# Ten gather-and-sum rounds: the last block of 14 tiles dealt out as two blocks of seven

## What was changed

The first 27 blocks of a round stay at 14 tiles. The 28th becomes two blocks of seven tiles each, in which a partition holds seven neighbouring rows instead of 14. All tables of the rounds (keys, flags, weights, indices, matrices for the carry) and the stores follow this split, and a round has 29 blocks. The number of gathers stays at 392 in each round.

```diff
+            LONG = NBR - 1
+            NBK = LONG + 2
+            PAIR = 2 * NBK
+            SPLIT = LONG * TR
+            LAST = TR // 2
+
+            def width(b):
+
+                return TR if b % NBK < LONG else LAST
...
                     @block.sync
...
+                        def load(tile, src, s):
+                            for dst, cut, w in parts(tile):
+                                sp.dma_start(dst, src[cut].rearrange("(b p t) -> p b t", p=P, t=w)).then_inc(s, 16)
...
-                                sp.dma_start(blocks(h_tab[1 - half][0:NP, :], TR)[k], rows[u][:, :, :]).then_inc(s_st[u], 16)
+                                sp.dma_start(rows_at(h_tab[1 - half], b), rows[u][:, 0:width(b), :]).then_inc(s_st[u], 16)
...
                     @block.gpsimd
...
-                                        rsem(pool, s_st[w], 16 * (1 + pr * NBR + half * (NBR // 2)), s_go)
+                                        rsem(pool, s_st[w], 16 * (1 + pr * NBK + half * ((NBK + 1 - w) // 2)), s_go)
                                 rsem(pool, s_mul, pr * PAIR + b + 1, s_go)
                                 gather(pool, h_tab[half][:, :], at(ix[half], k), g[u], s_g[u])
...
                     @block.vector
...
-                                dve.wait_ge(s_g[u], 16 * TR * (pr * NBR + b // 2 + 1))
-                                v.tensor_tensor(by_t(msg[u]), g[u][:, :, :], cols(at(pW, k), D), ALU.mult).then_inc(s_mul, 1)
+                                dve.wait_ge(s_g[u], 16 * (pr * EACH[u] + gathers(b)))
+                                v.tensor_tensor(by_t(msg[u], b), g[u][:, 0:w, :], cols(at(pW, k), D), ALU.mult).then_inc(s_mul, 1)
                                 dve.wait_ge(s_mul, n + 3)
                                 dve.wait_ge(s_fl, n + 1)
-                                v.tensor_tensor_scan(sc[u][:, :], pF[:, 0:TR * D], msg[u][:, :], 0.0, op0=ALU.mult,
+                                v.tensor_tensor_scan(sc[u][:, 0:w * D], pF[:, 0:w * D], msg[u][:, 0:w * D], 0.0, op0=ALU.mult,
                                                      op1=ALU.add).then_inc(s_scan, 1)
...
-                                v.tensor_tensor(rows[u][:, :, :], fx[u][:, 0:TR, :], cols(st[u][:, 4, :], D),
+                                v.tensor_tensor(rows[u][:, 0:w, :], fx[u][:, 0:w, :], cols(st[u][:, 4, 0:w], D),
                                                 ALU.mult).then_inc(s_rows, 1)
```

More of the change, by code:

```diff
@@ L932, in tables_by_destination, with spread_keys @@
             end_phase()
-        def spread_keys(dve, kt, keyr, pR, Am, Fm, row127, s_kr, s_tr, s_am):
+        def spread_keys(dve, firsts, lasts, keyr, pR, Am, Fm, row127, s_kr, s_tr, s_am):
             v = nc.vector
+            n = len(firsts)
             def matrices(b):
@@ L941, in matrices, with edge_keys, turn_keys @@
                 if b > 0:
-                    v.scalar_tensor_tensor(out=Fm[:, b, :], in0=pR[b % 4], scalar=kt[:, b - 1, TR - 1:TR], in1=row127[:, :],
+                    v.scalar_tensor_tensor(out=Fm[:, b, :], in0=pR[b % 4], scalar=lasts[b - 1], in1=row127[:, :],
                                            op0=ALU.is_equal, op1=ALU.mult)
-                v.scalar_tensor_tensor(out=Am[:, b, :], in0=pR[b % 4], scalar=kt[:, b, TR - 1:TR], in1=above[:, :],
+                v.scalar_tensor_tensor(out=Am[:, b, :], in0=pR[b % 4], scalar=lasts[b], in1=above[:, :],
                                        op0=ALU.is_equal, op1=ALU.mult).then_inc(s_am, 1)
-            for b in range(NBR):
+            for b in range(n):
                 ge(dve, s_tr, b - 1)
-                v.tensor_copy(keyr[b % 2][:, :], kt[:, b, 0:1].to_broadcast([P, P])).then_inc(s_kr, 1)
+                v.tensor_copy(keyr[b % 2][:, :], firsts[b].to_broadcast([P, P])).then_inc(s_kr, 1)
                 if b > 0:
                     matrices(b - 1)
[L951 to L956, removed]
+            matrices(n - 1)
+            dve.wait_ge(s_am, n)
+        def edge_keys(kt):
+            return [kt[:, b, 0:1] for b in range(NBR)], [kt[:, b, TR - 1:TR] for b in range(NBR)]
+        def turn_keys(pe, keyr, pR, s_kr, s_tr, s_am, n=NBR):
+            for b in range(n):
                 pe.wait_ge(s_kr, b + 1)
@@ L1052, in _ @@
                         o.restart()
-                        spread_keys(dve, kt, keyr, pR, Am, Fm, row127, s_kr, s_tr, s_am)
+                        spread_keys(dve, *edge_keys(kt), keyr, pR, Am, Fm, row127, s_kr, s_tr, s_am)
                         def join(b):
@@ L2020, in rounds, with first, gathers, rows_at @@
         def rounds():
-            PAIR = 2 * NBR
+            LONG = NBR - 1
[5 more added lines that the diff above has]
+                return TR if b % NBK < LONG else LAST
+            def first(b):
+                k = b % NBK
+                return k * TR if k <= LONG else SPLIT + LAST
+            def gathers(b):
+                return sum(width(k) for k in range(b % 2, b + 1, 2))
+            def rows_at(tab, b):
+                w = width(b)
+                return tab[P * first(b):P * (first(b) + w), :].rearrange("(p t) w -> p t w", t=w)
+            EACH = [gathers(PAIR - 2 + u) for u in range(2)]
             with ExitStack() as c:
@@ L2027, in rounds @@
                 ix = two("ix", [P, CO], I32)
-                kt, sd, wt, hd = [sb(f"round_{nm}", [P, NBR, TR], F32, c) for nm in ("key", "same", "weight", "head")]
-                Am = sb("round_A", [P, NBR, P], F32, c)
-                Fm = sb("round_F", [P, NBR, P], F32, c)
+                kt, sd, wt, hd = [sb(f"round_{nm}", [P, CO], F32, c) for nm in ("key", "same", "weight", "head")]
+                Am = sb("round_A", [P, NBK, P], F32, c)
+                Fm = sb("round_F", [P, NBK, P], F32, c)
                 keyr = two("keyr", [P, P])
@@ L2050, in rounds, with by_t, parts @@
                     "flags_spread", "last_copied", "squared", "normed", "tanh", "rows", "z_weighted", "z_added")]
-                wide = "(b p t) -> p b t"
                 def at(tab, b):
-                    return tab[:, b * TR:(b + 1) * TR]
-                def by_t(tile):
-                    return tile[:, :].rearrange("p (f t) -> p t f", t=TR)
+                    return tab[:, first(b):first(b) + width(b)]
+                def by_t(tile, b):
+                    return tile[:, 0:D * width(b)].rearrange("p (f t) -> p t f", t=width(b))
+                def parts(tile):
+                    return ((tile[:, 0:SPLIT].rearrange("p (b t) -> p b t", t=TR), slice(0, P * SPLIT), TR),
+                            (tile[:, SPLIT:CO].rearrange("p (b t) -> p b t", t=LAST), slice(P * SPLIT, NP), LAST))
                 with nc.Block(no_gpsimd_drain=True) as block:
@@ L2061, in _ @@
                     def _(sp):
-                        sp.dma_start(ix[0].rearrange("p (b t) -> p b t", t=TR), src_d.rearrange(wide, p=P, t=TR)).then_inc(s_ixa, 16)
+                        def load(tile, src, s):
+                            for dst, cut, w in parts(tile):
+                                sp.dma_start(dst, src[cut].rearrange("(b p t) -> p b t", p=P, t=w)).then_inc(s, 16)
+                        load(ix[0], src_d, s_ixa)
                         for tile, src in ((kt, key_sh[0, 1:NP + 1]), (sd, same_d), (wt, wgt_d)):
-                            sp.dma_start(tile[:, :, :], src.rearrange(wide, p=P, t=TR)).then_inc(s_ld, 16)
-                        qt = q_tab.rearrange(wide, p=P, t=TR)
-                        sp.dma_start(ix[1].rearrange("p (b t) -> p b t", t=TR), qt).then_inc(s_ixb, 16)
+                            load(tile, src, s_ld)
+                        load(ix[1], q_tab, s_ixb)
                         for u in range(2):
@@ L2071, in body @@
                             for b in range(PAIR):
[L2072 to L2076, removed]
+                                u, half, k = b % 2, b // NBK, b % NBK
+                                if b == NBK:
+                                    for w in (1, 0):
+                                        sp.wait_ge(s_g[w], 16 * (pr * EACH[w] + gathers(NBK - 1 - w)))
+                                    load(ix[0], q_tab, s_ixa)
                                 sp.wait_ge(s_rows, pr * PAIR + b + 1)
-                                sp.dma_start(blocks(h_tab[1 - half][0:NP, :], TR)[k], rows[u][:, :, :]).then_inc(s_st[u], 16)
+                                sp.dma_start(rows_at(h_tab[1 - half], b), rows[u][:, 0:width(b), :]).then_inc(s_st[u], 16)
                                 if last and half == 1 and k > 0:
@@ L2083, in body @@
                                 sp.wait_ge(s_zadd, (pr + 1) * PAIR)
-                                store_z(NBR - 1)
+                                store_z(NBK - 1)
                         def store_z(k):
-                            sp.dma_start(blocks(z_rows[0:NP, :], TR)[k].rearrange("p t w -> p (t w)"),
-                                         Z[:, k * TR * D:(k + 1) * TR * D]).then_inc(s_zst, 16)
```

(85 more changed lines are left out.)

## The computation

```python
    def _L2_gnn_ref(X, edge_vals, manifold_weights, edge_src, edge_dst):
        ...
        def spmm(H):
            return jax.ops.segment_sum(edge_vals[:, None] * H[edge_src], edge_dst, num_segments=n)
        H = X
        Z = manifold_weights[0] * H
        for l in range(1, L + 1):
            H = spmm(H)
            Hn = jnp.linalg.norm(H, axis=1, keepdims=True)
            H = H / (Hn + EPS) * jnp.tanh(Hn + EPS)
            Z = Z + manifold_weights[l] * H
        return Z
```

## Baseline

| | |
|---|---|
| median of three runs | 12170.47 us (12166.71 to 12178.72) |
| the profiled execution, its own time | 12178.12 us |
| its span in the profile | 12176.3 us |
| busy: VectorE, GpSimd | 8071.4 us (66%), 7717.4 us (63%) |
| busy: TensorE, ScalarE | 4699.5 us (39%), 2558.9 us (21%) |
| the ten rounds, first gather to last | 5606.5 to 10762.5 us |
| gathers in the rounds | 3920, median 944 ns each |

### Its profile

The page is one execution under the profiler, slowest core; times in us unless marked ns, Lnnn a source line. Parts: engine busy times, 40 slices in busy tenths (PEclk is TensorE's granted clock), DMA queues, the critical chain, the costliest instruction groups (busy, mean ns, idle before and its releaser), DMA issues. The chain is left out here.

```text
span 12176.3 us, 99611 instructions
## 1 busy us (share of the span) xinstructions
PE 4699.5 (39%) x20741; PEld 3101.0 (25%) x20741; DVE 8071.4 (66%) x18864; ACT 2558.9 (21%) x5491; POOL 7717.4 (63%) x8043
## 2 busy tenths in 40 slices
PE   6778881688998788773000000000000000000000
PEld 2345441574555655562000000000000000000000
DVE  8887775456774377677666767667676766655548
ACT  0222322122222222232111111111111111111331
POOL 6517771565775277704766767667676776767665
PEclk9998885568998799986555555555555555555555
DMA  2202114343112511063122222222222222333223
GB/s 92 86 19 59 29 27 86 94 91 46 26 26 61 108 25 25 25 157 85 53 49 49 52 49 52 49 49 52 49 52 49 51 49 52 77 91 101 70 81 120
DMA packets 914081, 749.18 MB, mean 62 GB/s; under 512 B 683659, under 2 KB 686860, under 8 KB 913612
## 3 DMA queue, kind: packets, MB, share of 16 engines
q1 hardware_dynamic: 652844, 486.95, 14.0%
q0 software_dynamic: 257152, 259.02, 12.3%
q10 hardware_dynamic: 3744, 0.19, 0.0%
HBM read 391.39 MB, written 354.17 MB: 61 GB/s over the span
## 5 line engine op out<-in xcount | busy, mean ns | idle before, releaser
L313 POOL DMA_INDIRECT round_g<-h_tab,round_ix x3920 | 3698.7, 944 | 1888.7 <-issue 1702.6
L2126 PE MATMUL round_pC<-round_sc,round_A 128*128 128x64 f32 x560 | 184.6, 426 | 4842.5 <-DVE round_sc L2198 4842.5
L1835 PE MATMUL conv_pU<-spl,conv_zT 128*128 128x320 f32 (+2 forms) x4704 | 1541.3, 457 | 52.3 <-DVE conv_cmb L1955 50.2
L2126 PEld LDWEIGHTS round_pC<-round_sc,round_A 128*128 128x128 f32 x560 | 140.1, 311 | 4887.1 <-issue 4887.1
L2195 DVE TENSOR_TENSOR round_msg<-round_g,round_pW 128x896 f32<-128x896 f32 x280 | 471.3, 1683 | 1054.7 <-DMA round_g<-h_tab,round_ix 1054.7
L1835 PEld LDWEIGHTS conv_pU<-spl,conv_zT 128*128 128x128 f32 (+2 forms) x4704 | 826.8, 196 | 463.3 <-issue 247.2
L1792 POOL DMA_INDIRECT mx_n<-conv_rows,conv_nx x784 | 769.0, 981 | 264.3 <-issue 237.7
L427 POOL DMA_INDIRECT r_rows<-m_rr,pos_src x392 | 389.6, 994 | 450.6 <-ACT m_rr L593 330.0
L1785 POOL DMA_INDIRECT conv_g<-y_rows,conv_ix x392 | 390.5, 996 | 409.4 <-DMA conv_ix<-src_d 267.8
L2140 ACT ACTIVATE round_pF<-round_same 128x896 f32<-128x896 f32 x281 | 259.1, 922 | 1847.4 <-DVE round_sc L2198 1835.8
L1879 ACT ACTIVATE conv_zT<-conv_pZ 128x256 f32<-128x256 f32 x784 | 299.3, 382 | 1448.3 <-PE conv_pZ L1825 1448.0
(11 more groups left out here) (375 smaller groups left out, 14188.1 us busy)
## 6 DMA issues: line engine op xcount, KB each, us to landing
h_tab<-round_rows SPq DMA_DIRECT2D x280, 448.0 KB, 2.6
round_g<-h_tab,round_ix POOLq DMA_INDIRECT x3920
mx_n<-bysrc_empty SPq DMA_DIRECT2D x56, 448.0 KB
n_conv_ga<-mx_n SPq DMA_DIRECT2D x56, 448.0 KB, 3.7
pair_sums<-sum_rows SPq DMA_DIRECT2D x28, 896.0 KB, 3.7
sum_g<-r_rows SPq DMA_DIRECT2D x28, 462.0 KB, 3.9
x_rows<-n_net_o SPq DMA_DIRECT2D x28, 455.0 KB, 3.4
xd_rows<-bysrc_gx SPq DMA_DIRECT2D x28, 448.0 KB, 2.5
```

The lines of the kernel that those rows point to most:

```text
L313: pool.indirect_dma_start(out=dst[:, t, :], out_offset=None, in_=table, in_offset=bass.IndirectOffsetOnAxis(ap=idx[:, t:t + 1], axis=0)).t ...
L1835: x = t_.matmul(pU[par].rearrange("p j o -> p (j o)"), zT[par][0:w, k, :], splw[0:w, k, :], start=(k == 0), stop=(k == 2))
```

## Measured

About level: a run takes 0.22% more time than it did.

The changed kernel took 12197.17 us (median of eleven runs, 12188.05 to 12208.69) against 12172.01 us for the kernel before (median of eleven). The ratio is 1.0022 with a 95% interval of 1.0013 to 1.0031, that is 16 to 38 us slower.

The account below looks back on a forecast made before the run. The prediction took GpSimd to set the pace within a round, with the loss only between rounds. At 1.2 us a round, ten rounds add 12 us, giving 12182 us, between 12171 and 12196 us.

Parts of the forecast that it names:

- GpSimd sets the pace within a round: Within a round: GpSimd keeps its 392 gathers; the change moves only the 20.67 us wait between rounds.
- Two blocks of seven need 19.1 to 19.6 us of VectorE instead of 14.44 us: VectorE at a round's end: wide operations halve from 9.78 to 4.89 us, so each block takes 9.55 to 9.8 us.
- The two terms that were to stay: In VectorE's chain for each block: carry wait of 1.35 us and tiny operations of 3.31 us, unchanged at half width.
- VectorE's idle time of 3.54 us ahead of the last block is won: Between the 27th block and the old last block: VectorE starts 3.54 us earlier, and only that idle time is won.
- Half a store may give back up to 0.5 us: Store after a round's last rows, 3.97 us before: storing half as much may save up to 0.5 us.
- 1.2 us a seam: Between rounds: rows end 1.1 to 1.7 us later, half a store gives some back; 1.2 us a round taken.
- Ten rounds at the same price: Over the whole kernel: 1.2 us in each of ten rounds, 12 us in all, giving 12182 us.
- The extra loads cost a microsecond or two once, mostly hidden: At the start of the rounds: extra loads and 29th key matrix cost a microsecond or two once, mostly behind first gathers.
- Its way to a slower time: Between rounds: half-width operations keep 60%, hand-overs grow; block 10.8 us, seam plus 3.6 us, 12206 us; chance of slower 0.14.

## Looking back

### Why the prediction named the right mechanism and too small a size

The main cause is shown: each block of seven repeats the part of VectorE's work that does not shrink with the width, and behind a round's last gather two such chains stand in a row where one stood. The seam, GpSimd's idle time between a round's last gather and the next round's first, rose from 20.40 to 22.52 us, nine times: 19.1 of the 25 us lost. With the two sevens at the head of the round it was 20.49 us. In every block nine tiny operations refine the reciprocal square root of the row norms, in nearly the same time at either width. With them left out, 29 blocks had the shorter seam (16.61 us against 18.04 us with 28); with them done twice, 29 blocks lost 6.09 us a seam, and 62 us in the time.

Point by point, means of nine seams:

1. *GpSimd sets the pace within a round, and the change acts only between rounds.* Right: outside 34 stalls (last section) the gathers kept their 1.248 us from start to start, and the seams carry 19.1 us of the loss.
2. *Two blocks of seven need 19.1 to 19.6 us of VectorE instead of 14.44 us.* This step failed most. They took 20.27 us (10.14 and 10.13) against 14.45 us, 5.8 us more instead of 4.7 to 5.2. The prediction halved the wide operations and added 0.25 us of start costs to a block; it needed 0.58 us. From 896 to 448 elements the product went from 1683 to 952 ns, the scan from 2023 to 1090 ns and the rows from 1092 to 624 ns: 110, 79 and 78 ns above one half. The largest part lies between the carry and the end of the reduction, 3.00 us instead of the halved 2.52 us. There VectorE also waits for ScalarE, whose square went from 912 to 538 ns and whose copy ahead of it takes 223 ns at either width. The two terms that were to stay did: the wait for the carry 1.35 us, the tiny operations 3.25 us instead of 3.31 us. The Trainium skill (VectorE: DVE Perf Modes, "The TRN2 errata — SBUF-src ops pay a fixed extra latency per instruction") gives (N + 151)/0.96 ns for an fp32 `tensor_tensor` add, from measurements at 512 and 2048 elements; an estimate by it is 624 ns for 448 elements and 1091 ns for 896. The trace agrees for the rows operation, a multiplication, with 624 and 1092 ns, and not for the product and the scan.
3. *VectorE's idle time of 3.54 us ahead of the last block is won.* The right term, read from a single seam: the mean over nine seams is 3.03 us (from -0.82 to 2.21 us), and 3.07 us were won.
4. *Half a store may give back up to 0.5 us.* It gave 0.63 us: from the end of the rows to the next gather 3.11 us instead of 3.74 us.
5. *1.2 us a seam.* With the measured terms 5.82 - 3.07 - 0.63 = 2.12 us.
6. *Ten rounds at the same price.* Behind the last round it was 3.0 us: from the start of the last gather to the start of the next stage's first, 40.61 us instead of 37.57 us.
7. *The extra loads cost a microsecond or two once, mostly hidden.* They cost 3.2 us, and nothing hid them: GpSimd's first gather waits for a mark that SyncE raises only behind its ten issues of loads, and it starts 1.2 us after the last of them, as it did behind five. With fifteen loads, in the kernel whose last blocks have ten and four tiles, it came 15.50 us after the first load, again 1.2 us behind the last.

In the traces of the kernel before and the changed kernel the rounds grew by 19.1 + 3.0 + 3.2 us less 3.8 us of shorter gaps between gathers, 21.5 us. The measured loss is 25 us, with an interval of 16 to 38 us that holds this; the rest lies within the scatter. The prediction had 12 us: the mechanism at the seam was right; the sizes of points 2 and 3 failed, above all the price of a block of seven, 10.13 us where the sum had at most 9.8 us, and so did the overlap in point 7 that was to hide the loads. The larger saving at the store (point 4) made the miss smaller. Its way to a slower time, a block of seven at 10.8 us and 12206 us, overstated the block (10.13 us), but 12197 us lies nearer to it than to 12182 us.

The Trainium skill (Perfetto Trace Analysis, "Optimizing Scalar/DVE Operations") says that where VectorE is not saturated but causes bubbles (idle time) on other engines, breaking up instructions may let work complete sooner. VectorE was busy 66% here and its chain was GpSimd's bubble, yet the bubble grew by 2.12 us. The kernels without the refining operations show the other side: there the same cut shortened it by 1.43 us.

With the two sevens first the kernel took 12187.46 us against 12174.81 us of the kernel before, 2 us less to 19 us more by the interval, although its seams were as short as before. In its trace the rounds are 9.8 us longer, and 6.1 us of that is a single wait in the first round: the third block's gathers wait for VectorE's first product, which comes only behind the key matrices. What stays open is why GpSimd's stalls between gathers differ among the kernels.

### What to carry to other kernels

Take an engine's time for a block apart into a fixed part and a part for each tile. By the sums of these kernels, cutting the last block in two pays only where the fixed part is smaller than the idle time that the engine has ahead of that block plus what a smaller store saves: here 5.8 us against 3.1 + 0.6 us lost, and without the refining operations 4.0 us against 4.8 + 0.6 us shortened the seam. How the tiles are shared between the two pieces (7 + 7 or 10 + 4) did not matter while the engine worked without a pause. A small block at the head has a price of its own where the first product comes late: the buffer it fills is wanted again sooner, here once for 6.1 us. Read such an idle time from all seams, not from one, and price a narrower operation from an operation of that width in the trace.

### What the runs showed of the hardware

In each trace GpSimd's run of gathers within the rounds is broken by 34 stalls of 2 to 4 us, exactly 112 gathers apart, with no other engine named. One of the kernel before:

```profile
6035.60 0.94 POOL L313 DMA_INDIRECT round_g<-h_tab,round_ix  x1 [3.70 <-issue]
```

From the start of the gather ahead of a stall to the start of the one behind it, they sum to 125 us in the kernel before, 122 us in the changed kernel, 126 us with the two sevens first, 125 us with ten and four, 112 us in both kernels without refining steps, and 108 to 109 us in both with six. The sums differ by up to 18 us, which is not far below the whole effect studied here, and they did not follow the amount of VectorE work; their cause was not tried.
